# Graph blocks on one core: each four-pass fp32 projection becomes three one-pass products of 12-bit parts, with the points accumulated in PSUM

## The chip, the core and the metric

The kernel runs on one NeuronCore of a Trainium2 chip. The core has five engines that run side by side and meet only at semaphores: TensorE (PE in the rows; its weight loads, which overlap its matmuls, are listed as PEld), VectorE (DVE), ScalarE (ACT), GpSimd (POOL) and SyncE (SP), which here only starts transfers. TensorE reads SBUF and writes PSUM, which has eight banks of 128 x 512 fp32 numbers. The metric is the device time of one execution in microseconds; lower is better.

## The reference

Two batches, 256 channels, 512 points each. A graph is built once from `ctx`: for every point its 8 nearest points by squared distance over the 512 features. Then 8 blocks run (2 layers of 4), each on the result of the one before:

```python
idx = knn(ctx, 8)
for i in range(4):                       # and once more for the second layer
    shortcut = points
    p = where(points >= 0, points, 0.01 * points)
    g = take_along_axis(p, idx)          # the 8 neighbours of every point
    c = einsum('oi,bin->bon', w[i], p)
    gn = einsum('oi,bikn->bokn', w[i], g)
    points = (c + gn.sum(axis=2)) / 9.0 + shortcut
```

The centre and the neighbour weights are the same array, and it has two slices, `w[0]` and `w[1]`; blocks 2 and 3 of a layer index past the end and use `w[1]` again. Everything is fp32. Since both weights are equal, `c + gn.sum` is `W p` times a 512 x 512 matrix of zeros and ones (with one more on the diagonal), which the kernel calls `near`.

## The kernel before, in words

With `b` the batch, the front of the kernel builds `near[b]`: 32 fp32 matmuls for the products of all pairs of points (`gram`, L321), norms (L334, L339), the distance keys on VectorE (`key_row`, L251), their mirrored half by transposes (`transpose_keys`, L346), and the 8 largest of every row by `nearest`: a max, a match-and-replace and a comparison that makes the mask (L261, L263, L266). The mask is transposed on TensorE (`transpose_mask`, L353 and L356) and copied to `near` by ScalarE (L199).

A step `s` (0 to 7, one block each) does, for both batches:

- `project` (L365): `W p` in full fp32, 8 matmuls of 256 columns for a batch (4 tiles of 128 points by 2 tiles of 128 channels). The trace holds two records for each, so 32 for a step.
- `split_hi` (L193, ScalarE) rounds the product to the one-pass format float32r, and `split_lo` (L274, VectorE) makes the rest. Each works on a half of a batch (two point tiles, 512 columns).
- `mix_tile` (L376): hi and lo times `near`, 8 matmuls of 512 columns in float32r for each of two channel tiles, 32 for a step with one record each.
- `update` (L281) adds a ninth of the mixed PSUM bank to `points` in SBUF, and `leaky` (L238) makes the next `p`. Both are on VectorE, once for each of the four (batch, channel tile) pairs.

TensorE's order in a step is project(0), project(1), mix(0) with its two tiles, mix(1) with its two tiles. Each engine runs its own list in order, as it is written by hand in the block of that engine; only semaphores tie them. Steps 1 to 7 are a loop on each engine. Step 0 is written out and interwoven with the end of the graph part. Each batch has its own PSUM banks: banks 0 to 3 for the mixed results, 4 to 7 for the projections. The weights are transposed on TensorE (L419) and copied by ScalarE (L211) before step 0.

## Time and profile before

| | us |
|---|---|
| median of 3 timed runs (lowest, highest) | 148.66 (148.29, 149.05) |
| span of the profiled execution, first to last instruction | 146.5 |
| that execution's own time: not listed apart from its span; median less span | 2.16 |

| engine | busy us | share of the span |
|---|---|---|
| PE | 141.6 | 97% |
| PEld | 115.2 | 79% |
| DVE | 88.2 | 60% |
| ACT | 36.4 | 25% |
| POOL | 1.2 | 1% |

TensorE's granted clock is 1.000 as the mean of the whole span. How to read it: busy time is the time in which an engine has an instruction under way. In the rows of a timeline the first number is the start in us after the span's first instruction and the second the duration. Of merged rows (x2, x4) it is the time from the first start to the last end, so that two starts of one row can be closer than one duration: each instruction's duration holds a part that the next one overlaps. The ends of matmuls are modelled. The chain in order of time gives for each piece what the end of the kernel waited for.

### The profile page before, as it was taken

To read this page: it belongs to the slowest core of one execution; us is meant where nothing else is said; L and a number is where in the kernel's file an instruction comes from. 1 tells how busy PE (TensorE), PEld (TensorE's weight loads), DVE (VectorE), ACT (ScalarE), POOL (GpSimd) and SP (SyncE) were. 2 spreads that over 40 slices of the span, in tenths; PEclk is the share of its full clock that TensorE was granted. 3 is DMA by queue.
4 is the path that set the end of the run, shared out by engine and by line. 5 is a ranking of instruction groups with operands and counts; after the bars stand their busy time and mean duration, and the time that the engine had idled before them with its cause. 6 is when DMAs were issued, how large, how long until landed. Compare 5 with 4: busy or idle time off the path is not lost.

```text
span 146.5 us, 1747 instructions
## 1 busy us (share of the span) xinstructions
PE 141.6 (97%) x661; PEld 115.2 (79%) x661; DVE 88.2 (60%) x145; ACT 36.4 (25%) x69; POOL 1.2 (1%) x9
## 2 busy tenths in 40 slices
PE   6999999999999999999999999999999999999991
PEld 1566568888788888888888888888888888888880
DVE  0565996999475367437744774377347635764431
ACT  3685060565401310230033003300320131013100
POOL 3000000000000000000000000000000000000000
...
GB/s 152 339 396 116 0 0 0 4 2 0 0 4 0 0 0 0 0 0 0 0 0 0 0 0 0 0 0 0 0 0 0 0 0 0 0 0 0 0 143 143
DMA packets 2819, 4.76 MB, mean 33 GB/s; under 512 B 256, under 2 KB 768, under 8 KB 2816
## 3 DMA queue, kind: packets, MB, share of 16 engines
...
q8 instruction: 2, 0.03, 0.1%
q14 instruction: 1, 0.01, 0.0%
...
## 4 chain that ended last, share of the span: by engine, by line
PE 92%; DMA 3%; DVE 1%; ACT 1%; SPq 1%; issue 0%
PE bank L376 40%; PE bank L365 38%; PE bank L321 9%; DMA xyz_sb<-in_ctx_dram 3%; PE bank L334 1%; PE bank L353 1%; PE bank L346 1%; SPq L135 1%; PE bank L339 1%; PE bank L419 1%; DVE square_sum L230 0%; DVE square_sum_lo L233 0%; DVE points L281 0%; ACT squares L164 0%; ACT square_sum_hi L169 0%
## 5 line engine op out<-in xcount | busy, mean ns | idle before, releaser
L365 PE MATMUL bank<-wT,p 128*128 (+1 forms) x256 | 56.8, 379 | 0.1
L365 PEld LDWEIGHTS bank<-wT,p 128*128 128x128 f32 x256 | 48.4, 190 | 7.0 <-issue 0.3
L193 ACT CAST proj_hi<-bank 128x512 fp32r<-128x512 f32 x32 | 18.8, 587 | 84.8 <-PE bank L365 84.8
L274 DVE TENSOR_TENSOR proj_lo<-bank,proj_hi 128x512 fp32r<-128x512 f32 x32 | 21.9, 691 | 28.2 <-ACT proj_hi L193 28.2
L376 PE MATMUL bank<-near,proj_hi 128*128 128x512 f32 x128 | 35.8, 402 | 0.0
L376 PE MATMUL bank<-near,proj_lo 128*128 128x512 f32 x128 | 34.2, 389 | 0.0
L281 DVE SCALAR_TENSOR_TENSOR points<-bank,points 128x512 f32<-128x512 f32 x32 | 22.1, 692 | 17.0 <-PE bank L376 17.0
L376 PEld LDWEIGHTS bank<-near,proj_lo 128*128 128x128 f32 x128 | 24.0, 188 | 5.1
L376 PEld LDWEIGHTS bank<-near,proj_hi 128*128 128x128 f32 x128 | 23.9, 188 | 4.7
L238 DVE SCALAR_TENSOR_TENSOR p<-points 128x512 f32<-128x512 f32 x32 | 22.0, 691 | 1.0
L321 PE MATMUL bank<-xyz_sb 128*128 128x512 f32 (+3 forms) x64 | 18.5, 444 | 0.0
L321 PEld LDWEIGHTS bank<-xyz_sb 128*128 128x128 f32 x64 | 11.3, 195 | 6.8 <-issue 3.1
L261 DVE MAX8 top<-keys 128x8 f32<-128x512 f32 x8 | 5.5, 684 | 0.0
L263 DVE MATCH_REPLACE8 marked<-top,keys 128x512 bf16<-128x512 f32 x8 | 5.4, 676 | 0.0
L164 ACT ACTIVATE squares<-xyz_sb 128x512 f32<-128x512 f32 x8 | 4.7, 623 | 2.2 <-DMA xyz_sb<-in_ctx_dram 2.2
L199 ACT CAST near<-bank 128x512 fp32r<-128x512 f32 x8 | 4.2, 602 | 1.2 <-PE bank L353 1.2
L251 DVE SCALAR_TENSOR_TENSOR keys<-bank,norm_pair 128x512 f32<-128x512 f32 (+3 forms) x8 | 3.6, 486 | 1.2 <-PE bank L321 1.2
L230 DVE TENSOR_TENSOR square_sum<-squares 128x512 f32<-128x512 f32 x2 | 1.4, 692 | 4.0 <-ACT squares L164 4.0
L178 ACT ACTIVATE norm_pair<-bank,norm_col 128x512 f32<-128x512 f32 (+3 forms) x8 | 3.6, 528 | 0.9 <-PE bank L339 0.9
L384 PE MATMUL bank<-zeros 128*128 128x512 bf16 x5 | 2.3, 629 | 1.2 <-DVE zeros L285 1.2
L230 DVE TENSOR_TENSOR square_sum<-square_sum,squares 128x512 f32<-128x512 f32 x4 | 2.8, 692 | 0.8 <-ACT squares L164 0.6
L187 ACT COPY keys<-bank 128x128 f32<-128x128 f32 (+2 forms) x6 | 1.8, 380 | 5.1 <-PE bank L346 5.1
...
## 6 DMA issues: line engine op xcount, KB each, us to landing
xyz_sb<-in_ctx_dram SPq DMA_DIRECT2D x8, 256.0 KB, 4.2
...
out_dram<-points SPq DMA_DIRECT2D x4, 256.0 KB, 2.0
w_sb<-in_fside_BxSxS_dram SPq DMA_DIRECT2D x2, 256.0 KB, 6.9
```

Source lines behind the costliest of these rows:

```text
L164: nc.scalar.activation(squares[b][:, t, :], xyz_sb[b][:, t, :], ACT.Square).then_inc(squared[b], 1)
L193: nc.scalar.copy(proj_hi[b][:, h * HALF:(h + 1) * HALF, :], proj_ps[b][h][:, :].rearrange("q (t c) -> q t c", c=C)).then_inc(hi_ready[b], 1)
L199: nc.scalar.copy(near[b][:, :, rows(r)], maskT_ps[b][r][:, :].rearrange("q (t n) -> q t n", n=P)).then_inc(near_ready[b], 1)
L230: nc.vector.tensor_tensor(square_sum[b][:, t - 1, :], first, squares[b][:, t, :], ALU.add).then_inc(summed[b], 1)
L238: return nc.vector.scalar_tensor_tensor(out=p[b][:, t, :], in0=points[b][:, t, :], scalar=SLOPE, in1=points[b][:, t, :], op0=ALU.mult, op1 ...
L261: nc.vector.max(out=top8[:, b, r, :], in_=keys[b][:, r, :]).then_inc(top8_found, 1)
L263: nc.vector.match_replace(out=marked[:, b, r, :], in_to_replace=top8[:, b, r, :], in_values=keys[b][:, r, :], imm_value=TAKEN).then_inc(to ...
L274: nc.vector.tensor_tensor(proj_lo[b][:, tiles, :], proj_ps[b][h][:, :].rearrange("q (t c) -> q t c", c=C), proj_hi[b][:, tiles, :].bitcast ...
L281: nc.vector.scalar_tensor_tensor(out=points[b][:, t, :], in0=mix_ps[b][t][:, :], scalar=1.0 / (NEIGHBOURS + 1), in1=points[b][:, t, :], op ...
L321: return nc.tensor.matmul(gram_ps[b][r][:, 0:N - r * P], xyz_sb[b][:, t, rows(r)], xyz_sb[b][:, t, r * P:N], start=(t == 0), stop=(t == DT ...
L365: mm = nc.tensor.matmul(to, p[b][:, t, rows(m)], weight(t), start=(t == 0), stop=(t == CT - 1))
L376: mm = nc.tensor.matmul(mix_ps[b][o][:, :], part[:, m, rows(o)], near[b][:, m, :], start=(part is proj_hi[b] and m == 0), stop=(part is pr ...
```

## The change

`W p` is no longer one fp32 matmul. `W` (already divided by 9) and `p` are each cut into a high part of 12 bits and a rest, both exact in float32r. With `p = p_hi - 2^-12 p_neg_lo` in scaled form, and in the same way `W`, three float32r products give the projection: `p_hi w_hi` and `p_neg_lo w_neg_lo` into one bank (`main_ps`), and the product of the sums `p_mid w_mid` into another (`mid_ps`). What ScalarE and VectorE do with the banks is: `main_up = main (1 + 2^-12)` (ACT, `scale_main`), `proj = main_up - mid` (DVE, `join`), then the split in hi and lo as before, but from `proj` in SBUF.

The parts of `p` come from a chain over three engines for each (batch, channel tile): `slope` (ACT, 0.01 x scaled points, read from PSUM), `p_up` (DVE, the leaky maximum scaled by 2^12), `p_hi` (ACT), `p_neg_lo` (DVE), `p_mid` (POOL, the sum of the two parts).

The points now live in PSUM banks 0 to 3: `mix_tile` of steps 1 to 7 accumulates onto them, and step 0's result gets `x` added once by VectorE (`seeded`). At the end ScalarE copies the banks to SBUF for the store. The projections of both batches share banks 4 to 7, so project(1) waits for `main_up` and `proj` of batch 0. `W` is transposed on the host; POOL makes its parts with five instructions of 1024 columns. The comparison of `nearest` is gone: ScalarE turns the transposed marks into `near` with a Relu, and POOL adds the identity to its diagonal blocks. Step 0's order on TensorE and ScalarE is changed to suit: two mark transposes of batch 0 stand between the projections, and the marks use banks 0 to 3. SP starts x of batch 0, then the weights, then x of batch 1.

```diff
-        wT = sb("wT", [P, W_COUNT, CT, C], F32)
-        points = [sb(f"points{b}", [P, CT, N], F32) for b in range(B)]
-        p = [sb(f"p{b}", [P, CT, N], F32) for b in range(B)]
+        w_sb = sb("w_sb", [P, W_COUNT * CT * C], F32)
+        w_ninth = sb("w_ninth", [P, W_COUNT * CT * C], F32)
+        w_hi_eps = sb("w_hi_eps", [P, W_COUNT * CT * C], F32)
+        w_hi = sb("w_hi", [P, W_COUNT, CT, C], F32R)
+        w_neg_lo = sb("w_neg_lo", [P, W_COUNT, CT, C], F32R)
+        w_mid = sb("w_mid", [P, W_COUNT, CT, C], F32R)
+        x_sb = [sb(f"x_sb{b}", [P, CT, N], F32) for b in range(B)]
+        p_slope = [squares[b][:, 0:CT, :] for b in range(B)]
+        p_up = [sb(f"p_up{b}", [P, CT, N], F32) for b in range(B)]
+        p_hi = [sb(f"p_hi{b}", [P, CT, N], F32R) for b in range(B)]
+        p_neg_lo = [sb(f"p_neg_lo{b}", [P, CT, N], F32R) for b in range(B)]
+        p_mid = [sb(f"p_mid{b}", [P, CT, N], F32R) for b in range(B)]
+        main_up = [sb(f"main_up{b}", [P, NT, C], F32) for b in range(B)]
+        proj = [sb(f"proj{b}", [P, NT, C], F32) for b in range(B)]
...
+        points = [[bank[0], bank[1]], [bank[2], bank[3]]]
+        main_ps = [bank[4], bank[5]]
+        mid_ps = [bank[6], bank[7]]
...
+            def p_mid_tile(b, t, s):
+                pool.wait_ge(p_neg_lo_ready[b], s * CT + t + 1)
+                nc.gpsimd.tensor_tensor(p_mid[b][:, t, :], p_hi[b][:, t, :].bitcast(F32),
+                                        p_neg_lo[b][:, t, :].bitcast(F32), ALU.add).then_inc(p_mid_ready[b], 1)
...
+            pool.wait_ge(w_loaded, 16)
+            nc.gpsimd.tensor_scalar(out=w_ninth[:, :], in0=w_sb[:, :], scalar1=1.0 / (NEIGHBOURS + 1), scalar2=None,
+                                    op0=ALU.mult).then_inc(w_stage, 1)
+            pool.wait_ge(w_stage, 1)
+            nc.gpsimd.tensor_scalar(out=flat(w_hi), in0=w_ninth[:, :], scalar1=SHRINK, scalar2=None,
+                                    op0=ALU.mult).then_inc(w_stage, 1)
+            pool.wait_ge(w_stage, 2)
+            nc.gpsimd.tensor_tensor(flat(w_neg_lo), flat(w_hi).bitcast(F32), w_ninth[:, :],
+                                    ALU.subtract).then_inc(w_stage, 1)
+            nc.gpsimd.tensor_scalar(out=w_hi_eps[:, :], in0=flat(w_hi).bitcast(F32), scalar1=EPS, scalar2=None,
+                                    op0=ALU.mult).then_inc(w_stage, 1)
+            pool.wait_ge(w_stage, 4)
+            nc.gpsimd.tensor_tensor(flat(w_mid), w_hi_eps[:, :], flat(w_neg_lo).bitcast(F32),
+                                    ALU.add).then_inc(w_ready, 1)
+            for b in range(B):
+                for t in range(CT):
+                    p_mid_tile(b, t, 0)
+            for b in range(B):
+                for r in range(NT):
+                    pool.wait_ge(near_copied[b], r + 1)
+                    nc.gpsimd.tensor_tensor(near[b][:, r, rows(r)], near[b][:, r, rows(r)].bitcast(F32),
+                                            ident[:, :], ALU.add).then_inc(near_ready[b], 1)
+            with pool.Fori(1, STEPS) as s:
+                for b in range(B):
+                    for t in range(CT):
+                        p_mid_tile(b, t, s)
...
+            def slope(b, t, of):
+                nc.scalar.mul(p_slope[b][:, t, :], of, UP * SLOPE).then_inc(slope_ready[b], 1)
+            def next_slope(b, t, s):
+                act.wait_ge(seeded[b], t + 1)
+                act.wait_ge(mixed[b], (s - 1) * CT + t + 1)
+                slope(b, t, points[b][t][:, :])
+            def p_hi_tile(b, t, s):
+                act.wait_ge(p_up_ready[b], s * CT + t + 1)
+                nc.scalar.mul(p_hi[b][:, t, :], p_up[b][:, t, :], SHRINK / UP).then_inc(p_hi_ready[b], 1)
+            def scale_main(b, h, s):
+                act.wait_ge(main_done[b], 2 * s + h + 1)
+                nc.scalar.mul(main_up[b][:, tiles_of(h), :], main_ps[h][:, :].rearrange("q (t c) -> q t c", c=C),
+                              1.0 + EPS).then_inc(main_up_ready[b], 1)
+            def split_hi(b, h, s):
+                act.wait_ge(proj_ready[b], 2 * s + h + 1)
+                nc.scalar.copy(proj_hi[b][:, tiles_of(h), :], proj[b][:, tiles_of(h), :]).then_inc(hi_ready[b], 1)
...
+            def p_up_tile(b, t, s, of):
+                dve.wait_ge(slope_ready[b], s * CT + t + 1)
+                nc.vector.scalar_tensor_tensor(
+                    out=p_up[b][:, t, :], in0=of, scalar=UP, in1=p_slope[b][:, t, :],
+                    op0=ALU.mult, op1=ALU.max).then_inc(p_up_ready[b], 1)
+            def p_neg_lo_tile(b, t, s):
+                dve.wait_ge(p_hi_ready[b], s * CT + t + 1)
+                nc.vector.scalar_tensor_tensor(
+                    out=p_neg_lo[b][:, t, :], in0=p_hi[b][:, t, :].bitcast(F32), scalar=UP, in1=p_up[b][:, t, :],
+                    op0=ALU.mult, op1=ALU.subtract).then_inc(p_neg_lo_ready[b], 1)
...
+            def join(b, h, s):
+                dve.wait_ge(main_up_ready[b], 2 * s + h + 1)
+                dve.wait_ge(mid_done[b], 2 * s + h + 1)
+                nc.vector.tensor_tensor(proj[b][:, tiles_of(h), :], main_up[b][:, tiles_of(h), :],
+                                        mid_ps[h][:, :].rearrange("q (t c) -> q t c", c=C),
+                                        ALU.subtract).then_inc(proj_ready[b], 1)
+            def split_lo(b, h, s):
+                dve.wait_ge(hi_ready[b], 2 * s + h + 1)
+                nc.vector.tensor_tensor(proj_lo[b][:, tiles_of(h), :], proj[b][:, tiles_of(h), :],
+                                        proj_hi[b][:, tiles_of(h), :].bitcast(F32), ALU.subtract).then_inc(lo_ready[b], 1)
...
+            for b in range(B):
+                for t in range(CT):
+                    dve.wait_ge(mixed[b], t + 1)
+                    nc.vector.tensor_tensor(points[b][t][:, :], points[b][t][:, :], x_sb[b][:, t, :],
+                                            ALU.add).then_inc(seeded[b], 1)
...
-            def project(b, s, weight):
-                pe.wait_ge(p_ready[b], s * CT + CT)
-                for m in range(NT):
-                    to = proj_ps[b][m // HALF][:, (m % HALF) * C:(m % HALF + 1) * C]
-                    for t in range(CT):
-                        mm = nc.tensor.matmul(to, p[b][:, t, rows(m)], weight(t), start=(t == 0), stop=(t == CT - 1))
-                    if m % HALF == HALF - 1:
-                        mm.then_inc(projected[b], 1)
...
+            def project(b, s, w_at):
+                pe.wait_ge(p_hi_ready[b], s * CT + CT)
+                pe.wait_ge(p_neg_lo_ready[b], s * CT + CT)
+                for h in range(2):
+                    if b == 1:
+                        pe.wait_ge(main_up_ready[0], 2 * s + h + 1)
+                    for i in range(HALF):
+                        to = main_ps[h][:, i * C:(i + 1) * C]
+                        for t in range(CT):
+                            nc.tensor.matmul(to, p_hi[b][:, t, rows(h * HALF + i)], w_at(w_hi, t),
+                                             start=(t == 0), stop=False)
+                        for t in range(CT):
+                            mm = nc.tensor.matmul(to, p_neg_lo[b][:, t, rows(h * HALF + i)], w_at(w_neg_lo, t),
+                                                  start=False, stop=(t == CT - 1))
+                    mm.then_inc(main_done[b], 1)
+                pe.wait_ge(p_mid_ready[b], s * CT + CT)
+                for h in range(2):
+                    if b == 1:
+                        pe.wait_ge(proj_ready[0], 2 * s + h + 1)
+                    for i in range(HALF):
+                        to = mid_ps[h][:, i * C:(i + 1) * C]
+                        for t in range(CT):
+                            mm = nc.tensor.matmul(to, p_mid[b][:, t, rows(h * HALF + i)], w_at(w_mid, t),
+                                                  start=(t == 0), stop=(t == CT - 1))
+                    mm.then_inc(mid_done[b], 1)
+            def mix_tile(b, o, s, first):
+                for h in range(2):
+                    for part, ready in ((proj_hi[b], hi_ready[b]), (proj_lo[b], lo_ready[b])):
+                        if o == 0:
+                            pe.wait_ge(ready, 2 * s + h + 1)
+                        for i in range(HALF):
+                            m = h * HALF + i
+                            opens = first and h == 0 and part is proj_hi[b] and i == 0
+                            mm = nc.tensor.matmul(points[b][o][:, :], part[:, m, rows(o)], near[b][:, m, :],
+                                                  start=opens, stop=(h == 1 and part is proj_lo[b] and i == HALF - 1),
+                                                  skip_group_check=not first)
...
+                pe.wait_ge(seeded[b], CT)
```

The removed functions `leaky`, `update`, `split_lo`, `project` and `mix_tile` are those printed above.

VectorE's loop over steps 1 to 7, in the kernel before (`points0` is batch 0's tensor, `bank0` to `bank7` are the PSUM banks):

```order
L281 SCALAR_TENSOR_TENSOR points0<-bank0,points0 128x512 [waits mixed0]
L238 SCALAR_TENSOR_TENSOR p0<-points0 128x512 [waits updated0]
...
L281 SCALAR_TENSOR_TENSOR points1<-bank2,points1 128x512 [waits mixed1]
L238 SCALAR_TENSOR_TENSOR p1<-points1 128x512 [waits updated1]
...
L274 TENSOR_TENSOR proj_lo0<-bank4,proj_hi0 128x512 [waits hi_ready0]
...
L274 TENSOR_TENSOR proj_lo1<-bank6,proj_hi1 128x512 [waits hi_ready1]
```

The same loop on VectorE in the changed kernel:

```order
L339 SCALAR_TENSOR_TENSOR p_up0<-bank0,squares0 128x512 [waits slope_ready0]
L346 SCALAR_TENSOR_TENSOR p_neg_lo0<-p_hi0,p_up0 128x512 [waits p_hi_ready0]
L338 REGISTER_ALU
L339 SCALAR_TENSOR_TENSOR p_up0<-bank1,squares0 128x512 [waits slope_ready0]
...
L339 SCALAR_TENSOR_TENSOR p_up1<-bank3,squares1 128x512 [waits slope_ready1]
L346 SCALAR_TENSOR_TENSOR p_neg_lo1<-p_hi1,p_up1 128x512 [waits p_hi_ready1]
L370 TENSOR_TENSOR proj0<-main_up0,bank6 128x512 [waits mid_done0,main_up_ready0]
L370 TENSOR_TENSOR proj0<-main_up0,bank7 128x512 [waits mid_done0,main_up_ready0]
L376 TENSOR_TENSOR proj_lo0<-proj0,proj_hi0 128x512 [waits hi_ready0] x2
L370 TENSOR_TENSOR proj1<-main_up1,bank6 128x512 [waits mid_done1,main_up_ready1]
...
L376 TENSOR_TENSOR proj_lo1<-proj1,proj_hi1 128x512 [waits hi_ready1] x2
```

The loop had 12 instructions that compute and has 16, and every `p_up` and `p_neg_lo` now waits for ScalarE. ScalarE's loop before had only these (and the same for batch 1):

```order
L193 CAST proj_hi0<-bank4 128x512 [waits projected0]
L192 REGISTER_ALU
L193 CAST proj_hi0<-bank5 128x512 [waits projected0]
L193 CAST proj_hi1<-bank6 128x512 [waits projected1]
L193 CAST proj_hi1<-bank7 128x512 [waits projected1]
```

ScalarE's loop in the changed kernel (`squares` is the memory in which the slope is kept), from the second tile on:

```order
L244 ACTIVATE squares0<-bank1 128x512 [waits mixed0]
L253 REGISTER_ALU
L254 ACTIVATE p_hi0<-p_up0 128x512 [waits p_up_ready0]
L244 ACTIVATE squares1<-bank2 128x512 [waits mixed1,seeded1]
L254 ACTIVATE p_hi1<-p_up1 128x512 [waits p_up_ready1]
L244 ACTIVATE squares1<-bank3 128x512 [waits mixed1,seeded1]
L258 ACTIVATE main_up0<-bank4 128x512 [waits main_done0]
L254 ACTIVATE p_hi1<-p_up1 128x512 [waits p_up_ready1]
L258 ACTIVATE main_up0<-bank5 128x512 [waits main_done0]
L263 CAST proj_hi0<-proj0 128x512 [waits proj_ready0] x2
L258 ACTIVATE main_up1<-bank4 128x512 [waits main_done1]
...
L263 CAST proj_hi1<-proj1 128x512 [waits proj_ready1] x2
```

It has 16 instructions that compute where it had 4. The last place is VectorE between step 0 and the loop. Before, the loop followed the last `split_lo` of step 0 directly:

```order
L274 TENSOR_TENSOR proj_lo1<-bank6,proj_hi1 128x512 [waits hi_ready1]
L274 TENSOR_TENSOR proj_lo1<-bank7,proj_hi1 128x512 [waits hi_ready1]
L306 UNCONDITIONAL_BRANCH
L306 ISA
L281 SCALAR_TENSOR_TENSOR points0<-bank0,points0 128x512 [waits mixed0]
```

In the changed kernel all four additions of `x` stand ahead of the loop:

```order
L376 TENSOR_TENSOR proj_lo1<-proj1,proj_hi1 128x512 [waits hi_ready1] x2
L425 TENSOR_TENSOR bank0<-bank0,x_sb0 128x512 [waits mixed0]
L425 TENSOR_TENSOR bank1<-bank1,x_sb0 128x512 [waits mixed0]
L425 TENSOR_TENSOR bank2<-bank2,x_sb1 128x512 [waits mixed1]
L425 TENSOR_TENSOR bank3<-bank3,x_sb1 128x512 [waits mixed1]
L427 UNCONDITIONAL_BRANCH
L427 ISA
L339 SCALAR_TENSOR_TENSOR p_up0<-bank0,squares0 128x512 [waits slope_ready0]
```

The first `p_up` of step 1, for batch 0, thus stands behind the addition that waits for batch 1's last mixed tile.

## Rows read from the trace of the kernel before

**Rows 1.** The page: the chain that ended last, by engine.
```profile
PE 92%; DMA 3%; DVE 1%; ACT 1%; SPq 1%; issue 0%
```

**Rows 2.** The chain in order of time: start us, us, what.
```profile
44.11 6.91 PE bank L365 x32
51.02 7.27 PE bank L376 x32
...
143.36 0.69 DVE points L281
```

**Rows 3.** Groups with shapes apart: line, engine, operation, shapes, count | busy us, mean ns | idle.
```profile
L376 PE MATMUL bank<-near,proj_hi 128*128 128x512 f32 x128 | 35.8, 402 | 0.0
L274 DVE TENSOR_TENSOR proj_lo<-bank,proj_hi 128x512 fp32r<-128x512 f32 x32 | 21.9, 691 | 28.2 <-ACT proj_hi L193 28.2
L193 ACT CAST proj_hi<-bank 128x512 fp32r<-128x512 f32 x32 | 18.8, 587 | 84.8 <-PE bank L365 84.8
L164 ACT ACTIVATE squares<-xyz_sb 128x512 f32<-128x512 f32 x8 | 4.7, 623 | 2.2 <-DMA xyz_sb<-in_ctx_dram 2.2
L266 DVE TENSOR_SCALAR mask<-marked 128x512 bf16<-128x512 bf16 x8 | 2.4, 294 | 0.3
```

**Rows 4.** Timeline, TensorE's matmuls of 2 columns in float32r: start us, duration us.
```profile
9.12 0.25 PE L334 MATMUL bank<-ones,square_sum_lo 128*128 128x2 f32 x1
...
9.79 0.25 PE L334 MATMUL bank<-ones,square_sum_lo 128*128 128x2 f32 x1
```

**Rows 5.** Timeline of a step in the loop: handing over between engines.
```profile
90.12 0.59 ACT L193 CAST proj_hi<-bank 128x512 fp32r<-128x512 f32 x1 [1.14 <-PE bank L365]
90.74 0.69 DVE L274 TENSOR_TENSOR proj_lo<-bank,proj_hi 128x512 fp32r<-128x512 f32 x1 [1.03 <-ACT proj_hi L193]
...
95.20 1.07 PE L376 MATMUL bank<-near,proj_hi 128*128 128x512 f32 x4
95.40 0.69 DVE L281 SCALAR_TENSOR_TENSOR points<-bank,points 128x512 f32<-128x512 f32 x1 [0.51 <-PE bank L376]
```

**Rows 6.** Timeline, the front until the first keys: VectorE and ScalarE.
```profile
6.80 0.69 DVE L230 TENSOR_TENSOR square_sum<-square_sum,squares 128x512 f32<-128x512 f32 x1 [0.32 <-ACT squares L164]
7.53 0.62 ACT L169 CAST square_sum_hi<-square_sum 128x512 fp32r<-128x512 f32 x1 [0.76 <-DVE square_sum L230]
8.05 2.18 ACT L164 ACTIVATE squares<-xyz_sb 128x512 f32<-128x512 f32 x4
...
13.04 0.69 DVE L233 TENSOR_TENSOR square_sum_lo<-square_sum,square_sum_hi 128x512 fp32r<-128x512 f32 x1 [1.52 <-ACT square_sum_hi L169]
13.65 1.29 DVE L238 SCALAR_TENSOR_TENSOR p<-points 128x512 f32<-128x512 f32 x2
14.86 1.68 DVE L251 SCALAR_TENSOR_TENSOR keys<-bank,norm_pair 128x512 f32<-128x512 f32 x4
```

**Rows 7.** Timeline, the rest of the front and step 0: VectorE and TensorE.
```profile
27.22 3.69 PE L365 MATMUL bank<-wT,p 128*128 128x256 f32 x16
...
35.67 1.28 DVE L274 TENSOR_TENSOR proj_lo<-bank,proj_hi 128x512 fp32r<-128x512 f32 x2
...
38.38 1.17 PE L376 MATMUL bank<-near,proj_hi 128*128 128x512 f32 x4
...
43.95 1.24 PE L365 MATMUL bank<-wT,p 128*128 x5
```

**Rows 8.** Timeline, GpSimd's last instructions: nothing runs on it behind them.
```profile
0.31 0.10 POOL L464 MEMSET const-bfloat16-1.0<- 128x1 bf16 x1
...
1.70 0.29 POOL L156 TENSOR_SCALAR_AFFINE_SELECT ident_bf<-ident_bf 128x128 bf16<-128x128 bf16 x1
```

**Rows 9.** Timeline, TensorE's first matmuls of 512 bf16 columns, by their weight loads.
```profile
2.02 0.15 PEld L384 LDWEIGHTS bank<-zeros 128*128 128x128 bf16 x1 [0.28 <-issue]
2.45 0.15 PEld L384 LDWEIGHTS bank<-zeros 128*128 128x128 bf16 x1 [0.28 <-issue]
```

**Rows 10.** Windows: stretch, its us, busy us (count) of PE, PEld, DVE, ACT, POOL, PEclk, DMA.
```profile
1.20:2.30 1.10, 1.10 (x3) 0.42 (x4) 0.00 (x0) 0.81 (x1) 0.56 (x3) 1.00 0.11 43
```

**Rows 11.** The page: transfers, KB each, us from issue to landing.
```profile
w_sb<-in_fside_BxSxS_dram SPq DMA_DIRECT2D x2, 256.0 KB, 6.9
```

More of the change, by code:

```diff
@@ L269, in split_lo @@
[L269 to L283 removed]
+                                        in_values=keys[b][:, r, :], imm_value=TAKEN).then_inc(marks_ready[b], 1)
@@ L285, in _, with step @@
+            def step(s):
+                for b in range(B):
+                    for t in range(CT):
+                        p_up_tile(b, t, s, points[b][t][:, :])
+                        p_neg_lo_tile(b, t, s)
+                for b in range(B):
+                    join(b, 0, s)
+                    join(b, 1, s)
+                    split_lo(b, 0, s)
+                    split_lo(b, 1, s)
             nc.vector.memset(zeros[:, :], 0.0).then_inc(zeros_ready, 1)
@@ L464 @@
     nc = _bacc.Bacc("TRN2", target_bir_lowering=False, num_devices=1)
+    laid_out = {n: _np.asarray(inputs[n]) for n in _INS}
+    laid_out['fside_BxSxS_0'] = laid_out['fside_BxSxS_0'].transpose(0, 2, 1)
     arrays, args = {}, []
     for name in _INS:
-        a = _np.ascontiguousarray(inputs[name])
+        a = _np.ascontiguousarray(laid_out[name])
         arrays[f"in_{name}_dram"] = a
```

257 lines of the change are left out of this document (134 added, 123 removed).

## The prediction

> **What bounds the kernel now.** I read the page's chain by engine first: TensorE holds 92% of the chain that ended last [rows 1]. The chain in order of time then shows steps 1 to 7 as nothing but TensorE: 6.91 us of project, 7.27 us of mix, again and again, with no wait of another engine between [rows 2]. A step is 14.18 us, and seven of them are 143.34 - 44.11 = 99.2 us. The groups show the reverse for the others: ScalarE waited 84.8 us for projections, VectorE 28.2 us for ScalarE [rows 3]. So the matmuls are the bound, and the slack lies on VectorE and ScalarE. The change takes work from the first and gives it to the others, so the sum has to be made for both.
>
> **TensorE's side of a step.** 32 records of 6.91/32 = 0.216 us go. Each is two passes of 256 columns, 0.108 a pass. 48 float32r matmuls of 256 columns come: 32 for main, 16 for mid. No row shows one. From below: two 2-column float32r matmuls start (9.79 - 9.12)/6 = 0.112 us apart, the price of the weight load alone [rows 4]. From above: the 512-column ones take 7.27/32 = 0.227 [rows 2], which is also load plus pass with nothing overlapped (0.112 + 0.108 = 0.220). The 512-column pace is 0.014 over its two passes of 0.1067, so I take 0.107 + 0.014 = 0.121, near the lower end, since 2-column and 512-column rows both look like the longer of load and pass. Project becomes 48 x 0.121 = 5.8 us, and TensorE alone would need 13.1 us a step instead of 14.18.
>
> **The chain of p.** In the loop VectorE and ScalarE now play ping-pong. VectorE's instruction is 0.69 and ScalarE's is 0.59 from PSUM, 0.62 from SBUF [rows 3]; a handover costs 0.03 either way (90.12 + 0.59 to 90.74 [rows 5]; 6.80 + 0.69 to 7.53 [rows 6]). Back to back, a VectorE instruction starts 1.29 - 0.69 = 0.60 after the one before and a ScalarE one (2.18 - 0.63)/3 = 0.52 [rows 6]. A tile costs p_up 0.72, p_hi 0.65, and 0.60 until the next p_up may start behind p_neg_lo: 1.97. The next slope is ready 1.14 after p_hi's start, 0.11 ahead of need, so it hides. From the first p_up to the end of the fourth p_neg_lo: 3 x 1.97 + 0.72 + 0.65 + 0.69 = **8.0 us**.
>
> From that end (time 0) to the next step's first p_up: TensorE, which waits for it, starts main(1) at 0.15; 24 matmuls of 0.121 end at 3.06. Meanwhile VectorE does two joins and two split_los of batch 0 until 2.6. join(1,0) needs the first half of mid at 2.57 + 0.20 (a matmul group's streaming ends when the next one starts, 95.20, and VectorE starts at 95.40 [rows 5]). It starts at 2.77, join(1,1) at 3.37, split_lo(1,1) ends at 5.4. mix(0,0) ends at 3.06 + 7.27/4 + 0.20 = 5.1, its slope at 5.67, so p_up starts at **5.7 us**. The period is 8.0 + 5.7 = **13.7 us**, above TensorE's 13.1. The loop changes hands: from TensorE to the ping-pong. Each step gains 14.18 - 13.7 = 0.5 us instead of 1.1, and TensorE idles 0.6 us ahead of project(1).
>
> p_mid on POOL: mid(1) needs it 2.1 us after p_neg_lo. POOL's rows are 0.10 for 1 column and 0.29 for 128 with one input [rows 8]: 0.0015 us a column, so 512 columns are 0.9, and 1.7 if a second operand doubles it. All of it hides behind main. In sentences of its own: the Trainium skill, "GPSIMD Engine Reference", section on elementwise cycle accounting, has 4497 ns for an fp32 addition of 2048 columns; an estimate by that page is 1.1 us here, which hides too.
>
> **Between step 0 and the loop.** All four additions of x stand ahead of the first p_up. The last waits for the last mix tile of step 0. Behind it: 0.20, then 0.60 until p_up starts; p_neg_lo(0,1) ends 1.97 + 2.06 = 4.0 later; 0.15 to TensorE. So TensorE stands still for 0.20 + 0.60 + 4.0 + 0.15 = **5.0 us**. Against the regular period, where p_up starts 10.33 - 5.7 = 4.6 us before mixing ends, the chain starts 0.8 after it: 5.4 us late. The first matmuls of the kernel run at 0.43 us per 512 columns (2.45 - 2.02 [rows 9]), against 0.227 in the loop, though the granted clock of that stretch is listed as 1.00 [rows 10]: the pace of 1.2 GHz beside that of 2.4. If 5 us of idling brings the low pace back, project(0) of step 1 takes 5.8 instead of 2.9 and project(1) starts 1.9 later. Bounds 0 and 1.9; no row shows a pause in the middle of the kernel; I take 1.0. The skill's "TensorE: Matmul & The Clock Gate", part on the clock gate, says that an array idle long enough is put back to half rate. By that alone the term would be 1.9; no row here has such a pause.
>
> **The front.** VectorE gets slope-fed p_ups for both batches ahead of the keys: they start 16.04 instead of 14.86 [rows 6], +1.2. Then come four p_neg_lo and four joins (8 x 0.60 = +4.8), two p instructions go from behind the keys (-1.2), and eight mask comparisons go (294 ns each [rows 3], 0.21 of it exposed: -1.7). Of VectorE's waits 0.8 us net is absorbed. The end of the nearest chain, which led to 35.67, so comes at 35.67 + 1.2 + 4.8 - 1.2 - 1.7 - 0.8 = 38.0. With it come the transposed marks that hold back mix(0,1), from 38.38 before [rows 7] to 38.4. TensorE's own list is ahead of that: the weights' transposes (0.9) and the cheaper projections are gone. Then mix(0,1) and mix(1), 5.45 us, end at 43.9, as before (43.95 [rows 7]): 0. POOL's weight parts: w took 6.9 us from issue to landing as the last transfer [rows 11] and is now one earlier, about 11 by my estimate; five instructions of 1024 columns at 1.6, or 3.2 for the two with two inputs, end by 19 to 22, ahead of project(0), 27.22 [rows 7]: hidden.
>
> One price is unknown. No row shows VectorE beside a working POOL, which has nothing after 2.0 us [rows 8]. If the two share nothing, the cost is 0. If each VectorE instruction with both operands in SBUF waits out POOL's, then the norm's rest and four p_ups (13.0 to 16.1) meet POOL's, each 1.6 or more: four waits of 1.6 are 6.4, less the 1.2 that the front has to spare before its keys are late: 5. I take 1.5, nearer to 0.
>
> **The sum,** on the profiled execution. Step 0's mixing ends at 43.9 + 1.5 = 45.4; first p_up 46.2; last p_neg_lo of step 1 54.2, with the pace 55.2; six periods of 13.7: 137.3 (13.69 unrounded); 3.06 + 7.27 to the end of mixing: 147.6. Before, that point is 143.36 - 0.20 = 143.16. A ScalarE copy (0.59) stands for VectorE's update (0.69): -0.1. Difference +4.35, span 150.9, and with the 2.16 that lie between span and median 153.0 us.
>
> **The rivals.**
> 1. *POOL blocks VectorE.* In sentences of its own: the Trainium skill, "SBUF — State Buffer", section on the two sides, says that POOL and a VectorE instruction with two SBUF inputs hold their shared ports in turn, for a whole instruction. From rows: with 5 for 1.5 in the front the time is 156.5. In the loop, p_neg_lo of the next tile starts 1.28 us after the last one's end; a p_mid of 0.9 fits, one of 1.7 would hold it 0.4, three tiles and a split_lo: up to 1.5 a step, 10 in all. For it: p_neg_lo and split_lo have both operands in SBUF. Against: nothing in these rows. From 156 up, likeliest 157; chance 0.25.
> 2. *TensorE stays the bound, and it gets faster.* If a tile of the ping-pong took under 1.8 us instead of 1.97 (overlap across engines that these rows don't show), the period would be TensorE's, at the lower pace 48 x 0.112 + 7.27 = 12.65. Project(0) of step 1 starts at 50, and seven periods end the mixing at 138.6: 4.6 before 143.16, so 144. For it: TensorE has 1.1 to 1.5 us a step to give. Against: the ping-pong's terms are all rows. It decides from 0.15 us a tile. Chance 0.05.
> 3. *No difference.* Pace 0.112 (24 x 0.009 x 7 = -1.5), POOL and clock free (-2.5): 149.0. Chance 0.10.
> 4. *Load and pass don't overlap,* 0.227 each: 24 x 0.106 = 2.5 a step, 17 in all: 170. Against: the 2-column row is below 0.12. Chance 0.04.
>
> The forecast itself, 150 to 155.5, has 0.56. A difference of 0.5% (0.74 us) is what a measurement of this kernel can tell. Faster: rival 2 and a little of 3, 0.07. Same: 0.09. Slower: 0.84. Range 149.2 to 158.0: rival 2, rival 4 and the upper part of rival 1 lie outside.
>
> **What would show it.** TensorE idle for about 5 us behind step 0, waiting through p_neg_lo; a period of 13.7 in which PE waits about 0.6 ahead of project(1), and p_up starts 1.97 apart; float32r matmuls of 256 columns 0.121 apart; p_mid 0.9 to 1.7. A wait of VectorE for POOL, or VectorE instructions longer than 0.69 while POOL works, shows rival 1. A period under 13.2 or above 14.2 in the loop makes the prediction wrong in its main term.

## The result: 8.2% slower, beyond the range, and the profile after

The changed kernel takes 161.11 us (median of 4 runs, 160.27 to 161.48), the kernel before in the same series 148.69 (4 runs, 148.29 to 149.05). The ratio is 1.082, interval 1.079 to 1.086. The forecast was 153.0 with a range of 149.2 to 158.0: the direction was right, the size was not. The profiled execution took 160.27 us, its span is 158.5. Ratios and intervals, here and below, leave out single executions that took over 1.5% longer than the fastest of the same kernel.

The page of the changed kernel, busy time and the chain by engine:

```profile
PE 138.8 (88%) x773; PEld 114.2 (72%) x773; DVE 111.0 (70%) x173; ACT 92.8 (59%) x167; POOL 60.7 (38%) x55
...
PE 64%; DVE 16%; ACT 9%; issue 5%; DMA 3%; SPq 1%; DVEq 0%; ACTq 0%
```

TensorE held 92% of the chain before [rows 1] and holds 64% now; VectorE, ScalarE and "issue" (handovers) have taken 30%. TensorE lost only 2.8 us of busy time. Three stretches tell where the time went.

**The front.** VectorE and, below, GpSimd, from the norms on (start us, duration us, of merged rows from the first start to the last end):

```profile
13.96 0.69 DVE L333 TENSOR_TENSOR square_sum_lo<-square_sum,square_sum_hi 128x512 fp32r<-128x512 f32 x1 [1.52 <-ACT square_sum_hi L220]
14.57 3.34 DVE L339 SCALAR_TENSOR_TENSOR p_up<-x_sb,squares 128x512 f32<-128x512 f32 x4
17.83 1.67 DVE L353 SCALAR_TENSOR_TENSOR keys<-bank,norm_pair 128x512 f32<-128x512 f32 x4
19.42 3.50 DVE L346 SCALAR_TENSOR_TENSOR p_neg_lo<-p_hi,p_up 128x512 fp32r<-128x512 f32 x2
...
24.23 4.53 DVE L346 SCALAR_TENSOR_TENSOR p_neg_lo<-p_hi,p_up 128x512 fp32r<-128x512 f32 x2
```
```profile
12.73 2.77 POOL L185 TENSOR_SCALAR w_ninth<-w_sb 128x1024 f32<-128x1024 f32 x1 [10.71 <-DMA w_sb<-in_fside_BxSxS_dram]
15.59 2.91 POOL L188 TENSOR_SCALAR w_hi<-w_ninth 128x1024 fp32r<-128x1024 f32 x1
18.58 2.35 POOL L191 TENSOR_TENSOR w_neg_lo<-w_hi,w_ninth 128x1024 fp32r<-128x1024 f32 x1
21.01 3.09 POOL L193 TENSOR_SCALAR w_hi_eps<-w_hi 128x1024 f32<-128x1024 f32 x1
24.19 2.35 POOL L196 TENSOR_TENSOR w_mid<-w_hi_eps,w_neg_lo 128x1024 fp32r<-128x1024 f32 x1
```

Two p_neg_lo of 0.69 each should take 1.29 together. They take 3.50 and 4.53, and end at 22.92 and 28.76. GpSimd reads SBUF almost without a pause from 12.73 to 26.54 and goes straight on with p_mid. The keys in between, which read one operand from PSUM, have the pace of before (1.67 against 1.68 [rows 6]). The mixing of step 0 ends at 51.67 (its last pair of matmuls starts at 51.22 and streams for 0.45) instead of the 43.95 of before [rows 7].

Taken singly, the stretched instructions differ by what GpSimd runs beside them. A p_neg_lo that starts at 19.42, within w_neg_lo (two inputs), takes 2.05 us, and one at 24.23, within w_mid (two inputs), 2.85. Within GpSimd's one-input instructions VectorE loses much less. Beside w_ninth, square_sum_lo and the p_up at 14.57 take 0.69 each, although both their operands are in SBUF. Beside w_hi and beside w_hi_eps one instruction each takes 1.52, and the p_up at 17.23, still within w_hi, takes 0.68 again:

```profile
15.78 1.52 DVE L339 SCALAR_TENSOR_TENSOR p_up<-x_sb,squares 128x512 f32<-128x512 f32 x1
...
19.42 2.05 DVE L346 SCALAR_TENSOR_TENSOR p_neg_lo<-p_hi,p_up 128x512 fp32r<-128x512 f32 x1
21.40 1.52 DVE L346 SCALAR_TENSOR_TENSOR p_neg_lo<-p_hi,p_up 128x512 fp32r<-128x512 f32 x1
...
24.23 2.85 DVE L346 SCALAR_TENSOR_TENSOR p_neg_lo<-p_hi,p_up 128x512 fp32r<-128x512 f32 x1
```

The late keys have a second effect. TensorE waits for them, 3.05 and then 1.25 us:

```profile
30.89 0.52 PE L455 MATMUL bank<-ident,keys 128*128 128x128 f32 x3 [3.05 <-DVE keys L353]
32.66 0.80 PE L455 MATMUL bank<-ident,keys 128*128 128x128 f32 x3 [1.25 <-DVE keys L353]
```

Behind these pauses its granted clock is low, as a window shows (us, then busy us of PE, PEld, DVE, ACT, POOL, PEclk, DMA):

```profile
33.46:36.80 3.34, 3.34 (x18) 3.34 (x19) 2.38 (x6) 1.20 (x3) 0.00 (x0) 0.55 0.02 5
```

Step 0's first projection runs in it, two 256-column matmuls in 0.43 us instead of 0.24. VectorE waits 1.46 us for its result, where it waits 0.57 us in run 1 below, in which this stretch has a clock of 1.00.

**Behind step 0.** The chain in order of time:

```profile
46.31 5.53 PE bank L502 x24
52.02 0.46 issue
52.48 0.69 DVE p_up L339
53.20 0.64 ACT p_hi L254
...
55.85 0.70 DVE p_neg_lo L346
56.55 0.56 issue
57.11 0.79 PE bank L477 x2
57.90 0.43 PE bank L480 x2
```

TensorE stands still for 5.3 us, and then two 256-column matmuls take 0.43 us instead of the 0.24 they take in the loop. Windows of the changed kernel, in the same form as above, give the granted clock behind that pause, 1.2 GHz for nearly all of it, and then 2.4:

```profile
57.00:60.50 3.50, 3.39 (x16) 3.40 (x17) 1.57 (x4) 2.23 (x4) 2.17 (x2) 0.52 0.02 5
60.70:64.40 3.70, 3.70 (x33) 3.70 (x33) 3.17 (x6) 2.80 (x5) 1.30 (x1) 1.00 0.00 0
```

**The loop.** The chain, one period, from mixing to mixing:

```profile
78.47 7.28 PE bank L502 x32
85.83 0.51 PE bank L477 x2
...
87.09 0.60 ACT main_up L258
87.69 0.63 ACT p_hi L254
88.34 0.70 DVE p_neg_lo L346
89.28 0.50 PE bank L477 x2
...
92.42 7.28 PE bank L502 x32
```

A step is 92.42 - 78.47 = 13.95 us, against 14.18 [rows 2]. TensorE has finished project(0) and waits for p_neg_lo ahead of project(1), as forecast.

### The profile page after: what moved, and what is told of

It is laid out like the page before. It is cut to its first block, busy times and chain, and to the rows that moved or that the text cites. A ratio compares the mean times of both kernels' runs of the same rounds, so it can differ in the third digit from the quotient of the medians.

```text
span 158.5 us, 2290 instructions
## 1 busy us (share of the span) xinstructions
PE 138.8 (88%) x773; PEld 114.2 (72%) x773; DVE 111.0 (70%) x173; ACT 92.8 (59%) x167; POOL 60.7 (38%) x55
## 4 chain that ended last, share of the span: by engine, by line
PE 64%; DVE 16%; ACT 9%; issue 5%; DMA 3%; SPq 1%; DVEq 0%; ACTq 0%
PE bank L502 36%; PE bank L477 11%; PE bank L480 9%; DVE p_neg_lo L346 8%; PE bank L490 6%; ACT p_hi L254 3%; DMA xyz_sb<-in_ctx_dram 3%; ACT main_up L258 3%; DVE p_up L339 2%; DVE keys L353 2%; DVE top L361 2%; ACT norm_pair L228 1%; DVE marked L363 1%; ACT near L239 1%; DVE square_sum_lo L333 1%
## 5 line engine op out<-in xcount | busy, mean ns | idle before, releaser
L169 POOL TENSOR_TENSOR p_mid<-p_hi,p_neg_lo 128x512 fp32r<-128x512 f32 x32 | 42.0, 1315 | 62.2 <-DVE p_neg_lo L346 62.2
L346 DVE SCALAR_TENSOR_TENSOR p_neg_lo<-p_hi,p_up 128x512 fp32r<-128x512 f32 x32 | 27.4, 862 | 20.1 <-ACT p_hi L254 20.1
L477 PE MATMUL bank<-w_hi,p_hi 128*128 (+1 forms) x128 | 29.1, 311 | 7.7 <-DVE p_neg_lo L346 7.2
L254 ACT ACTIVATE p_hi<-p_up 128x512 fp32r<-128x512 f32 x32 | 20.1, 632 | 21.8 <-DVE p_up L339 21.8
L477 PEld LDWEIGHTS bank<-w_hi,p_hi 128*128 128x128 f32 x128 | 21.5, 207 | 11.8 <-issue 8.7
L480 PE MATMUL bank<-w_neg_lo,p_neg_lo 128*128 (+1 forms) x128 | 27.2, 296 | 0.0
L263 ACT CAST proj_hi<-proj 128x512 fp32r<-128x512 f32 x32 | 19.4, 625 | 10.6 <-DVE proj L370 10.6
L370 DVE TENSOR_TENSOR proj<-main_up,bank 128x512 f32<-128x512 f32 x32 | 20.5, 683 | 5.0 <-PE bank L490 4.4
L376 DVE TENSOR_TENSOR proj_lo<-proj,proj_hi 128x512 fp32r<-128x512 f32 x32 | 20.7, 688 | 1.3
L480 PEld LDWEIGHTS bank<-w_neg_lo,p_neg_lo 128*128 128x128 f32 x128 | 21.5, 206 | 0.0
```

The lines of the kernel that those rows point to most:

```text
L169: nc.gpsimd.tensor_tensor(p_mid[b][:, t, :], p_hi[b][:, t, :].bitcast(F32), p_neg_lo[b][:, t, :].bitcast(F32), ALU.add).then_inc(p_mid_rea ...
L254: nc.scalar.mul(p_hi[b][:, t, :], p_up[b][:, t, :], SHRINK / UP).then_inc(p_hi_ready[b], 1)
L346: nc.vector.scalar_tensor_tensor(out=p_neg_lo[b][:, t, :], in0=p_hi[b][:, t, :].bitcast(F32), scalar=UP, in1=p_up[b][:, t, :], op0=ALU.mul ...
L370: nc.vector.tensor_tensor(proj[b][:, tiles_of(h), :], main_up[b][:, tiles_of(h), :], mid_ps[h][:, :].rearrange("q (t c) -> q t c", c=C), A ...
L376: nc.vector.tensor_tensor(proj_lo[b][:, tiles_of(h), :], proj[b][:, tiles_of(h), :], proj_hi[b][:, tiles_of(h), :].bitcast(F32), ALU.subtr ...
L477: nc.tensor.matmul(to, p_hi[b][:, t, rows(h * HALF + i)], w_at(w_hi, t), start=(t == 0), stop=False)
```

## The experiments

All edits are against the changed kernel, or against another experiment where that is said. Ratios are to the kernel before, run on the same chip in the same series (medians 148.99 to 149.24). It took 148.69 in the series of the result, so a difference between medians of two series can be off by about 0.5 us.

**1. Weight parts off GpSimd.**

```diff
-            pool.wait_ge(w_loaded, 16)
-            nc.gpsimd.tensor_scalar(out=w_ninth[:, :], in0=w_sb[:, :], scalar1=1.0 / (NEIGHBOURS + 1), scalar2=None,
-                                    op0=ALU.mult).then_inc(w_stage, 1)
...
+            pool.wait_ge(p_neg_lo_ready[1], CT)
...
+            act.wait_ge(w_loaded, 16)
+            nc.scalar.mul(w_ninth[:, :], w_sb[:, :], 1.0 / (NEIGHBOURS + 1)).then_inc(w_stage, 1)
...
```

So w_ninth, w_hi and w_hi_eps are ScalarE's, and GpSimd's two additions wait for the last p_neg_lo.

> The weights' three one-input instructions go from POOL to ScalarE, and POOL's two additions for the weights wait until batch 1's p_neg_lo is made, so that POOL runs nothing while VectorE makes p_up and p_neg_lo of step 0. Theory (POOL's instruction holds back a VectorE instruction with both operands in SBUF): the four p_neg_lo of step 0, now 1.5 to 2.9 us, fall to 0.69, the third p_up from 1.5 to 0.69, the last mix of step 0 ends near 46 instead of 51.7 us, and the time is about 155 (from 161.1). Rival (the front is late because the weight parts and p_mid are ready late on POOL): w_mid is ready no earlier than now (near 26.5 us), so the time stays at 160 to 162.

Measured: 153.58 us (153.00 to 154.15), ratio 1.031 [1.026, 1.035]: 7.5 us back, somewhat more than expected. VectorE in the same place of this kernel:

```profile
13.88 2.50 DVE L340 SCALAR_TENSOR_TENSOR p_up<-x_sb,squares 128x512 f32<-128x512 f32 x4
...
17.89 1.29 DVE L347 SCALAR_TENSOR_TENSOR p_neg_lo<-p_hi,p_up 128x512 fp32r<-128x512 f32 x2
...
20.48 1.28 DVE L347 SCALAR_TENSOR_TENSOR p_neg_lo<-p_hi,p_up 128x512 fp32r<-128x512 f32 x2
21.68 0.69 DVE L362 MAX8 top<-keys 128x8 f32<-128x512 f32 x1
```
```profile
21.85 2.36 POOL L186 TENSOR_TENSOR w_neg_lo<-w_hi,w_ninth 128x1024 fp32r<-128x1024 f32 x1 [19.80 <-DVE p_neg_lo L347]
```

The p rows are short again: 3.34 - 2.50, 3.50 - 1.29 and 4.53 - 1.28 make 6.3 us of the 7.5. The MAX8, which reads one SBUF operand, is 0.69 although GpSimd starts its addition within it. Step 0's mixing ends at 44.4. The weight parts are ready no earlier than before (w_mid ends at 26.65, in the changed kernel at 26.54), so the rival, that they came late, is excluded. TensorE has no long wait for keys here, and its clock from 27 to 32 us is 1.00, so this run also gives back the 0.9 us that the low clock cost in the front.

**2 and 3. A second GpSimd instruction behind each p_mid of the loop, that reads SBUF (2) or only writes it (3).**

```diff
                         p_mid_tile(b, t, s)
+                        nc.gpsimd.tensor_tensor(w_hi_eps[:, 0:256], w_ninth[:, 0:256], w_ninth[:, 512:768], ALU.add)   # 2
+                        nc.gpsimd.memset(w_hi_eps[:, 0:768], 0.0)                                                      # 3
```

> In the loop POOL runs one more addition of 256 columns, SBUF to SBUF, behind each p_mid (its result is not used). It lies beside the start of the next tile's p_neg_lo on VectorE. Theory (a POOL instruction that reads SBUF holds back VectorE's instruction with two SBUF operands): p_neg_lo gets 0.5 to 0.7 us longer for tiles 2 to 4, the step grows from 13.94 to 15 to 16 us, the whole by 7 to 14 us. Rival (no sharing in the loop; the front's long instructions have another cause): p_neg_lo stays at 0.69, p_mid is 0 to 0.2 us late, which main hides, and the step stays within 0.1 of 13.94.

> As the run before, but the additional POOL instruction is a memset of 768 columns, about as long (0.7 us), that reads nothing from SBUF. Theory in its narrow form (only a POOL instruction that reads SBUF holds VectorE back): p_neg_lo 0.69 and the step 13.94. In its wide form (any POOL instruction does): as the run before, 15 to 16 us.

Measured (one run each): 169.61 us with the reads, 161.85 with the writes. By form, and then a stretch of a step, the first kernel and then the second:

```profile
L351 DVE SCALAR_TENSOR_TENSOR p_neg_lo<-p_hi,p_up 128x512 fp32r<-128x512 f32 x32 | 35.2, 1104 | 19.6 <-ACT p_hi L259 19.6
...
110.07 1.20 POOL L213 TENSOR_TENSOR w_hi_eps<-w_ninth 128x256 f32<-128x256 f32 x1
110.59 1.23 DVE L381 TENSOR_TENSOR proj_lo<-proj,proj_hi 128x512 fp32r<-128x512 f32 x1
```
```profile
L350 DVE SCALAR_TENSOR_TENSOR p_neg_lo<-p_hi,p_up 128x512 fp32r<-128x512 f32 x32 | 28.2, 886 | 20.1 <-ACT p_hi L258 20.1
...
105.46 1.36 DVE L380 TENSOR_TENSOR proj_lo<-proj,proj_hi 128x512 fp32r<-128x512 f32 x2
105.61 0.74 POOL L213 MEMSET w_hi_eps<- 128x768 f32 x1
```

The mean p_neg_lo of the changed kernel is 862 ns, front included. The write, 0.74 us long, leaves it near there (886); the read lifts it to 1104 and costs 8.5 us, with a step of 15.3. Part of that is indirect: the addition takes GpSimd up to 1.26 us, so it pushes p_mid back into the p_neg_los of the third and fourth tiles (1.29 and 1.20 us; the second tile's stays at 0.69). The direct effect is in the last rows. The split_lo that starts at 110.59, within the added addition, ends at 111.82, 0.55 behind the addition's end. The two split_los of run 3 have a memset beside them and take 1.36 together, with a step of 14.1. So it isn't that GpSimd works, but that it reads SBUF.

**4. Step 1 written out, each addition of x directly ahead of its p_up.**

```diff
+                        if isinstance(s, int):          # step 1, written out on each engine
+                            dve.wait_ge(mixed[b], t + 1)
+                            nc.vector.tensor_tensor(points[b][t][:, :], ..., x_sb[b][:, t, :], ALU.add).then_inc(seeded[b], 1)
                         p_up_tile(b, t, s, points[b][t][:, :])
```

> Step 1 is written out on every engine, with the addition of x to each PSUM tile directly ahead of that tile's p_up, and TensorE waits for the additions behind its projections. Theory (the stall behind step 0 comes from the place of the four additions): TensorE's 5.4 us of idling before project(0) of step 1 shrink to under 1 us, its matmuls stay at 0.119 us instead of 0.213, granted clock 1.00 there, and the time falls by 5 to 6.5 us to about 155. Rival (the stall is the ping-pong's latency, which the additions only cover): a wait of 3 us or more stays, and the time falls by less than 3 us.

Measured: 161.55 us, ratio 1.082 [1.079, 1.086]: nothing won. The expected gain of 5 to 6.5 us did not come. VectorE now waits twice in each tile, because slope comes behind the addition and p_up behind slope, 3.35 us a tile:

```profile
51.09 0.69 DVE L389 TENSOR_TENSOR bank<-bank,x_sb 128x512 f32<-128x512 f32 x1
52.44 0.69 DVE L344 SCALAR_TENSOR_TENSOR p_up<-bank,squares 128x512 f32<-128x512 f32 x1 [0.66 <-ACT squares L248]
53.83 0.69 DVE L351 SCALAR_TENSOR_TENSOR p_neg_lo<-p_hi,p_up 128x512 fp32r<-128x512 f32 x1 [0.69 <-ACT p_hi L258]
54.44 0.69 DVE L389 TENSOR_TENSOR bank<-bank,x_sb 128x512 f32<-128x512 f32 x1
```

TensorE's pause became two, of 2.08 and 2.06 us, and the granted clock behind both was low all the same, as the windows behind them show:

```profile
54.67:59.20 4.53, 4.53 (x24) 4.39 (x24) 2.50 (x5) 1.91 (x4) 2.45 (x2) 0.62 0.02 4
61.33:65.70 4.37, 4.37 (x24) 4.37 (x25) 2.52 (x5) 2.41 (x4) 1.26 (x1) 0.61 0.00 0
```

**5. The same, but each addition one tile ahead, in VectorE's pauses.**

```diff
+                if isinstance(s, int):
+                    seed(0, 0)
+                    seed(0, 1)
                 for b in range(B):
                     for t in range(CT):
                         p_up_tile(b, t, s, points[b][t][:, :])
+                        if isinstance(s, int) and (b, t) == (0, 1):
+                            seed(1, 0)
+                        if isinstance(s, int) and (b, t) == (1, 0):
+                            seed(1, 1)
                         p_neg_lo_tile(b, t, s)
```

> Step 1 written out as in the run that gained nothing, but each addition of x stands one tile ahead, in VectorE's pause while ScalarE makes p_hi, so that the next slope can be made in time. Theory (there the addition, the slope, p_up, p_hi and p_neg_lo stood one behind the other, 3.36 us a tile): tiles 1.97 to 2.1 us apart in step 1, the last p_neg_lo 5 to 5.5 us behind the last mixing instead of 9.4, the time 156.5 to 157.5. Rival (the low clock after any pause eats it): over 159.

Measured: 155.83 us (155.23 to 156.35), ratio 1.047 [1.042, 1.051]. The p_ups are 1.98 apart and 5.3 us come back, a little more than expected. From the last pair of matmuls of step 0's mixing to the first pair of step 1's it is 8.71 us (50.63 to 59.34) instead of 13.15 (51.22 to 64.37). So 4.4 us come from this place, and as the granted clock is 1.00 there, they hold the price of the low clock too. The rest lies outside it: the front of this execution ended 0.6 us earlier.

**6. TensorE kept busy in the gap** by 22 matmuls of 512 bf16 columns that nobody reads, ahead of step 1.

```diff
+            for _ in range(22):
+                nc.tensor.matmul(warm_ps[:, :], zeros[:, 0:P], zeros[:, :], start=True, stop=True)
```

> TensorE runs 22 matmuls of 512 bf16 columns of zeros into a free bank behind step 0, where it stood still 5.4 us (their result is not used). Theory (idling drops the granted clock and that costs what project(0) of step 1 loses): granted clock 1.00 through step 1, the 16 main matmuls 0.119 us apart instead of 0.213, project(1) no longer late: the time falls by 0.5 to 1.2 us to about 160.2. Rival (float32r matmuls behind the additions are slow for another reason, such as PSUM written by VectorE): the pace stays 0.213 and the time 161.

Measured: 160.21 us, ratio 1.074 [1.069, 1.079]. The granted clock from 57.00 to 60.50 and from 60.70 to 64.40 is 1.00, and two 256-column matmuls of project(0) take 0.24 us behind the same additions, which excludes the rival. In the profile the stretch from mixing to mixing is 12.52 us (52.36 to 64.88) instead of 13.15, 0.6 us less. The median is 0.9 us below the changed kernel's, and 0.75 below that of run 7, which gained nothing and ran in the same series (the two ratios alone would give 1.2). The price of the low clock behind step 0 is thus 0.6 to 0.9 us. The low clock in the front is still there (0.50 from 32 to 37 us).

**7. p_hi of the last tile ahead of scale_main(0,0) on ScalarE.**

```diff
-                scale_main(0, 0, s)
                 p_hi_tile(1, 1, s)
+                scale_main(0, 0, s)
```

> In ScalarE's step p_hi of the fourth tile comes ahead of scale_main(0,0), which waits for TensorE. Theory (the loop is bound by the ping-pong of VectorE and ScalarE, and this wait adds 0.2 us to it): the step goes from 13.94 to 13.7 us and the time falls by 1.2 to 1.7 us to 159.4 to 159.9. Rival (TensorE or POOL bounds the loop): the step stays at 13.94 and the time at 160.9 to 161.3.

Measured: 160.96 us, ratio 1.079 [1.074, 1.084], the step still 13.94. The expected gain did not come: main_up, which the chain above lists, ended just when p_hi could start anyway, a tie.

**8. The edits of 1, 5 and 7 together.**

> Weight parts off POOL, ScalarE's order and the additions in the pauses together. If the three causes are apart: 161.1 - 7.5 - 1.5 - 4.2 = 147.9 us, beside 148.7 to 149.2 for the kernel before: ratio 0.99 to 0.995. If they hide behind one another (the front ends earlier, but something else binds): 149.5 or more.

Measured: 149.09 us (12 runs, 148.48 to 150.13), ratio 1.0005 [0.998, 1.003], clock 1.000: level with the kernel before, and between the two values expected. The 1.5 us put down to ScalarE's order were not there to gain (run 7). TensorE's waits ahead of the projections of step 1 are 1.20 and 0.84 us, and the clock stays at 1.00 behind them. What is left is the step of 13.95.

**9, 10 and 11. Shortening the step.** On top of 8, in steps 2 to 7, the fourth tile's slope and p_up are drawn ahead of p_hi and p_neg_lo of the third (9); then one (10) or both (11) p_mids of batch 1 go to VectorE behind its last p_neg_lo.

```diff
-                p_hi_tile(1, 0, s)
-                next_slope(1, 1, s)
+                next_slope(1, 1, s)                     # 9, ScalarE; VectorE's p_ups alike
+                p_hi_tile(1, 0, s)
...
+                    dve.wait_ge(p_neg_lo_ready[1], s * CT + t + 1)      # 10: t = 1; 11: t = 0, 1
+                    nc.vector.tensor_tensor(p_mid[1][:, t, :], p_hi[1][:, t, :], p_neg_lo[1][:, t, :], ALU.add)
```

> On top of the run with all three changes: in steps 2 to 7 batch 1's two slopes and two p_ups come ahead of its p_his and p_neg_los, so that ScalarE and VectorE overlap. Theory of the ping-pong alone: the last p_neg_lo ends 7.5 us behind the first p_up instead of 8.06, TensorE's wait ahead of project(1) shrinks from 0.9 to 0.4, the step is 13.4, the time 149.1 - 6 x 0.5 = 146. Rival (POOL and VectorE hold each other back): the two p_neg_lo now run back to back, so p_mid(1,0) waits for both, p_mid(1,1) is ready 2.5 us or more behind the last p_neg_lo instead of 1.4, mid of batch 1 is late and the first split_lo of batch 0 gets over 1 us long: step 13.8 to 14.3, time 148.5 to 151.

> As the run beside it, with p_mid(1,1) of steps 2 to 7 on VectorE (0.6 us) behind the last p_neg_lo, and the three others on POOL. If POOL's and VectorE's holding each other back is what eats the gain: mid of batch 1 is no longer late, the split_los stay near 0.69, the step is 13.4 to 13.7, the time 146 to 147.8. If VectorE has no room left: 13.9 or more.

> As the kernel before last (fourth tile's slope and p_up drawn ahead), but in steps 2 to 7 both p_mids of batch 1 are on VectorE, behind its last p_neg_lo, so that GpSimd reads nothing while the two p_neg_los of batch 1 run. Theory (the 1.82 us in the pair of p_neg_los was GpSimd's p_mid of the first tile): the pair takes 1.29 instead of 2.59, TensorE starts project(1) up to 1.2 us earlier; VectorE's list is longer by 2 x 0.6, so p_up of the next step starts about 3.2 instead of 2.7 us behind the first mix matmul. Step 7.65 + 2.9 + 3.2 = 13.75 us, time 152.9 - 6 x 0.83 = 147.9. If VectorE's longer list hides behind mixing as well, 13.3 and 145.5. Rival (the pair is long for another reason, such as two VectorE instructions back to back with all operands in SBUF): the pair stays at 2.59, the step at 14.6 or above, the time at 153 to 156.

Measured: run 9 152.88 us, ratio 1.028 [1.025, 1.032]; run 10 152.89, 1.027 [1.024, 1.029]; run 11 146.19 (6 runs, 146.01 to 148.31), 0.984 [0.979, 0.988]. VectorE and GpSimd in one step, of 9, then of 11:

```profile
90.89 2.59 DVE L356 SCALAR_TENSOR_TENSOR p_neg_lo<-p_hi,p_up 128x512 fp32r<-128x512 f32 x2
...
91.65 1.28 POOL L170 TENSOR_TENSOR p_mid<-p_hi,p_neg_lo 128x512 fp32r<-128x512 f32 x1 [1.42 <-DVE p_neg_lo L356]
```
```profile
88.49 1.48 DVE L355 SCALAR_TENSOR_TENSOR p_neg_lo<-p_hi,p_up 128x512 fp32r<-128x512 f32 x2
...
89.88 1.29 DVE L411 TENSOR_TENSOR p_mid<-p_hi,p_neg_lo 128x512 fp32r<-128x512 f32 x2
```

With the p_neg_los closer together, p_mid of the third tile falls between them: it starts at 91.65, and the second p_neg_lo, which should end at 92.2, ends at 93.48, after p_mid's end at 92.93 plus about 0.55. The step became 14.6, more than either theory of 9 gave, and TensorE waited 1.17 us. Run 10 moved the wrong p_mid: the third tile's stayed, the pair still took 2.59, and the expected gain did not come. With both gone from GpSimd, TensorE starts project(1) without a wait. Its chain has the first and the last mixing of steps 2 to 7 here:

```profile
66.29 7.28 PE bank L527 x32
...
133.90 7.29 PE bank L527 x32
```

The period is (133.90 - 66.29) / 5 = 13.5 us, between the two values expected, and run 11 is 1.6% faster than the kernel before.

## Why the prediction was wrong

**The step that failed: "No row shows VectorE beside a working POOL ... I take 1.5, nearer to 0."** The front was to end step 0's mixing at 45.4; it ended at 51.67, 6.3 us later. The stretching shown above is 6.3 us where 1.5 was taken: 4.8. Another 0.7 is the front's start in this execution (13.96 against 13.27 in run 1, where the inputs landed earlier), and 0.5 is the rest of the front, costed too short (43.9 against the 44.4 of run 1). The last 0.3 is 0.9 less 0.6. The 0.9 is the low clock in the front, a term that the prediction did not have. The 0.6 is a wait for products of points in run 1, which the late VectorE of the changed kernel does not meet.

Not only the choice but its upper end of 5 was too low. The weight parts were to end at 19 to 22 and ended at 26.5. GpSimd began them at 12.7 and not at 11, and its one-input instructions of 1024 columns, put at 1.6 us by the 128-column row [rows 8], took 2.77 to 3.09 (the two with two inputs took 2.35, less than the 3.2 assumed). So they met all four p_neg_los, where the bound counted only the norm and p_ups as exposed. The p_neg_los gave 5.5 of the 6.3 us. By GpSimd's instructions, the two weight parts with two inputs gave 3.5, p_mid 1.1 and the one-input instructions 1.7.

**Rival 1 was the mechanism,** at 0.25, and its price of 156.5 to 157 was too small for the same reason. Runs 1 to 3 show it: VectorE's instructions with both operands in SBUF wait while GpSimd reads SBUF. The Trainium skill's "SBUF — State Buffer", section on two separate sides, has this as a lock: whichever of the two starts first has the shared ports for its whole instruction. The rows agree where GpSimd's instruction has two inputs: the p_neg_los of 19.42 and 24.23 end 0.54 behind w_neg_lo and w_mid, and the second one of run 9 ends 0.55 behind p_mid. So does run 3, where a write alone held nobody. They don't agree for GpSimd's one-input instructions: beside w_ninth (2.77 us) nothing was held, and beside w_hi and w_hi_eps (2.91 and 3.09) VectorE lost 0.8 us once and went on before their ends. For these the measurement decides; why they hold less is not shown. The prediction knew the rule, saw nothing in the rows against it, and still priced it near nothing, since all the rows came from a kernel in which GpSimd stood idle. In the loop of the changed kernel the rival cost nothing: p_mid is 1.29 and p_neg_lo's next start 1.3 behind, as the rival itself had set the limit (1.28). Run 2 shows how near that was.

**The loop's period was 0.25 us short,** 13.95 for 13.69; six periods make 1.5. The ping-pong was the bound, as predicted, with p_ups 1.99 apart (1.97). No term is large: TensorE starts 0.25 behind p_neg_lo's end (89.28 against 89.03; taken as 0.15), its 24 matmuls until mixing take 2.97 (2.91), the mixed tile 1.84 (1.82), p_up stands 0.63 behind its slope (0.60), and the four tiles take 8.06 (8.01). Run 7 excludes ScalarE's wait for scale_main(0,0).

**What came out as forecast.** The pace of a 256-column float32r matmul is 0.96/8 = 0.120 (0.121). The stretch from step 0's mixing to step 1's is 20.1 us (20.1), its stand-still 5.3 us between TensorE's instructions (5.0). That is due to all four additions ahead of the first p_up: run 5 leaves waits of 1.20 and 0.83 us of it. The clock term behind step 0 is 0.6 to 0.9 (1.0): run 6; the 1.0 was chosen between the bounds 0 and 1.9 without a row, so that it came near is luck. "TensorE: Matmul & The Clock Gate", the Trainium skill's page, says in the part on the clock gate that idling puts the array back to half rate. The rows agree (0.52 behind the 5.3 us), but by that rule alone the term was to be 1.9, and less than half of that showed in the time. p_mid takes 1.29 (0.9 to 1.7) and hides.

**The sum.** Span 158.5 - 150.9 = 7.6: front 6.3, loop 1.5, the rest -0.2. The remaining 0.5 to the median is 0.8 of scatter (the profiled execution, 160.27, is the quickest of the four) less 0.4, since span and time of that execution lie 1.77 apart and not 2.16.
